# Attention probabilities: which engine divides the third and fourth row tile by their sums

## The chip, the cores and the metric

The kernel runs on one core of a Trainium2 chip. The core has five engines that run at the same time and wait for one another by semaphores: TensorE (PE, matrix products; its weight loads are listed as PEld), VectorE (DVE), ScalarE (ACT), GpSimd (POOL) and SyncE (SP), which issues most transfers. Each engine takes its own instructions strictly in order. SBUF is the working memory, PSUM the memory into which PE writes. The metric is the device time of one execution in microseconds; lower is better.

## The reference

Two layers run one after the other on x of 2 x 512 x 256 floats. The first is an attention in which an index selects 32 keys per row, with a mixture of experts beside it; the second is a state space scan with a sparse MLP beside it. What matters here is the end of the attention, for 16 heads of 128 and both batches:

```python
scores = jnp.einsum('bthd,btkd->bhtk', q, k_sel) * hd ** (-0.5)
scores = jnp.where(valid[:, None], scores, NEG)
p = jax.nn.softmax(scores, axis=-1)
o = jnp.einsum('bhtk,btkd->bthd', p, v_sel)
return o.reshape(B, S, H * hd) @ wo
```

The kernel computes the softmax over all earlier keys with the unselected ones masked: exponentials of a row, their sum, and the division of the row by the sum. The division is what the change speaks of.

## The kernel before

The attention stage goes through 32 heads (16 per batch), one per step. A head has 512 rows, which lie in four row tiles of 128 (j = 0 to 3). Row tile j has only the keys up to its own end, so it is 128 x 128, 128 x 256, 128 x 384 and 128 x 512 wide; `width(j)` says so. Products run as three fp32r products of a high and a low part (`matmul3`, L57 to L59), so each operand of a product is copied as a high part (by ACT or POOL) and then has a low part taken from it (by DVE or POOL).

Each engine has a function `step(h, u, before, now, after)` with its own work of one step in written order; nothing reorders it. A step works on three heads at once: `now` is head h, `before` is head h-1, `after` is head h+1. `u` and `v` name the two halves of the double buffers. `heads` (L1003 on) calls the steps: the first one by itself, then a loop of two steps per turn for each batch, and the last ones by themselves.

What a step does, in the names that the rows use:

- PE: `turn(h, j)` transposes the probabilities of row tile j, block by block (L1186, `ps<-ident,sc`, j+1 transpositions); `project` makes the next head's queries from `xnT` and `wq`; `weigh` multiplies the transposed probabilities of head h-1 with the values (`ps<-pT_h,v_h`); `score` makes the scores of head h+1 (`kT_h`, `qT_h`); `output` multiplies head h-1 with `wo` (`ps<-wo_h,oT_h`).
- ACT: `query` copies the projected queries out of PSUM (L1244); `exponential` makes the exponentials of one row tile in place in `sc`, with the row sum beside it (L1255); `turned` copies the transposed probabilities out of PSUM (L1248, `pT_h`); `weighed` copies the weighted values (L1261, `oT_h`).
- DVE: `query`, `turned` and `weighed` take the low parts (L1296, L1318, L1326); `masked` adds the selection's mask to the scores and takes the row's minimum (L1304, `sc`, `nmax`); `normalise` (L1311, L1313) takes the reciprocal of a row sum into `rrec` and multiplies the row tile by it in place.
- POOL splits the weights of the next heads and of the next layer, and gathers and adds the experts' outputs (indirect transfers).

A transposition of row tile j waits for two things: for the division (`pr_ready`) and for the low part that last used the same PSUM bank (`pt_lo`).

Of the kernel before, what the change touches and what calls it, by code (L numbers as in the profile page):

```python
# [66 lines left out]
def two_layers(nc, x, wq_idx, wk_idx, w_iw, wq, wk, wv, wo, w_router, e_weights,  # L67
# [30 lines left out]
    with ExitStack() as top:  # L98
# [844 lines left out]
        with ExitStack() as c:  # L943
# [39 lines left out]
            sc_ready = sem("a_sc_ready")  # L983
            exp_ready = sem("a_exp")
            r_ready = sem("a_r")
            pr_ready = sem("a_pr")
            pt_ps = sem("a_pt_ps")
            pt_hi = sem("a_pt_hi")
            pt_lo = sem("a_pt_lo")
# [29 lines left out]
            with nc.Block() as block:  # L1019
# [133 lines left out]
                def _(pe):  # L1153
# [26 lines left out]
                                kT_l[:, b * S:b * S + width(j)], True, True).then_inc(sc_ps, 1)  # L1180

                    def turn(h, u, j):
                        pe.wait_ge(pr_ready, TB * h + (j + 1))
                        pe.wait_ge(pt_lo, TB * h + (j + 1))
                        for n in range(j + 1):
                            last = pe.transpose(ps[:, PT0 + j % 2, n * P:(n + 1) * P],  # L1186
                                                pr[:, u, j, n * P:(n + 1) * P], ident[:, :])
                        last.then_inc(pt_ps, 1)
# [51 lines left out]
                @block.scalar  # L1240
                def _(act):
                    def query(h, u):
                        act.wait_ge(a_q_ps, h + 3)
                        act.activation(qT_h[:, u, :], ps[:, Q, :], ACT.Copy).then_inc(q_hi, 1)  # L1244

                    def turned(h, u, j):
                        act.wait_ge(pt_ps, TB * h + (j + 1))
                        act.activation(  # L1248
                            pT_h[:, u, 0:j + 1, j * P:(j + 1) * P],
                            ps[:, PT0 + j % 2, 0:width(j)].rearrange("p (c t) -> p c t", t=P),  # L1250
                            ACT.Copy).then_inc(pt_hi, 1)

                    def exponential(h, u, j):
                        act.wait_ge(sc_ready, TB * h + (j + 2 + 1))
                        act.activation(pr[:, u, j, 0:width(j)], sc[:, u, j, 0:width(j)],  # L1255
                                       ACT.Exp, bias=nmax[:, u, j:j + 1], scale=-1.0,
                                       accum_out=rowsum[:, u, j:j + 1]).then_inc(exp_ready, 1)

                    def weighed(h, u):
                        act.wait_ge(pv_ps, h + 1)  # L1260
                        act.activation(oT_h[:, u, :], ps[:, PV, :], ACT.Copy).then_inc(o_hi, 1)  # L1261

                    def step(h, u, before, now, after):
                        v = 1 - u
                        if now is not None:
                            turned(h, u, 0)
                        if after is not None:
                            query(h + 1, v)
                        if now is not None:
                            exponential(h, u, 3)  # L1270
                            turned(h, u, 1)
                        if before is not None:
                            weighed(h - 1, v)
                        if now is not None:
                            turned(h, u, 2)
                            turned(h, u, 3)
                        if after is not None:
                            exponential(h + 1, v, 0)
                            exponential(h + 1, v, 1)
                            exponential(h + 1, v, 2)  # L1280

                    heads(act, step)
                    act.wait_ge(al_in, 32)
                    act.activation(a_neg[:, :, :], a_neg[:, :, :], ACT.Exp).then_inc(s_a, 1)
                    norm_root(act, 0, norm2)

                @block.vector
                def _(dve):
                    dve.sem_inc(q_lo, 1)
                    dve.sem_inc(o_lo, 1)  # L1290
                    dve.sem_inc(sc_ready, 2)
                    dve.sem_inc(pt_lo, 2)

                    def query(h, u):
                        dve.wait_ge(q_hi, h + 1)
                        dve.tensor_tensor(qT_l[:, u, :], ps[:, Q, :], qT_h[:, u, :].bitcast(F32),  # L1296
                                          ALU.subtract).then_inc(q_lo, 1)

                    def masked(h, u, b, j):


                        dve.wait_ge(sc_ps, TB * h + (j + 1))
                        dve.sem_inc(stand, 1)
                        dve.tensor_tensor_reduce(  # L1304
                            sc[:, u, j, 0:width(j)], ps[:, S0 + j % 2, 0:width(j)],
                            index[:, b * TB + j, 0:width(j)], -SCALE, 3e38, ALU.add, ALU.min,
                            nmax[:, u, j:j + 1]).then_inc(sc_ready, 1)

                    def normalise(h, u, j):
                        dve.wait_ge(exp_ready, TB * h + (j + 1))  # L1310
                        dve.reciprocal(rrec[:, u, j:j + 1], rowsum[:, u, j:j + 1]).then_inc(r_ready, 1)  # L1311
                        dve.wait_ge(r_ready, TB * h + (j + 1))
                        dve.tensor_scalar(pr[:, u, j, 0:width(j)], pr[:, u, j, 0:width(j)],  # L1313
                                          rrec[:, u, j:j + 1], None, ALU.mult).then_inc(pr_ready, 1)

                    def turned(h, u, j):
                        dve.wait_ge(pt_hi, TB * h + (j + 1))
                        dve.tensor_tensor(  # L1318
                            pT_l[:, u, 0:j + 1, j * P:(j + 1) * P],
                            ps[:, PT0 + j % 2, 0:width(j)].rearrange("p (c t) -> p c t", t=P),  # L1320
                            pT_h[:, u, 0:j + 1, j * P:(j + 1) * P].bitcast(F32),
                            ALU.subtract).then_inc(pt_lo, 1)

                    def weighed(h, u):
                        dve.wait_ge(o_hi, h + 1)
                        dve.tensor_tensor(oT_l[:, u, :], ps[:, PV, :], oT_h[:, u, :].bitcast(F32),  # L1326
                                          ALU.subtract).then_inc(o_lo, 1)

                    def step(h, u, before, now, after):
                        v = 1 - u  # L1330
                        last = isinstance(h, int) and h == NB * H
                        if last:

                            norm_stats(dve, 0, norm2)
                        if now is not None:
                            normalise(h, u, 2)
                        if after is not None:
                            query(h + 1, v)
                        if now is not None:
                            turned(h, u, 0)  # L1340
                            turned(h, u, 1)
                            normalise(h, u, 3)
                        if before is not None:
                            weighed(h - 1, v)
                        if after is not None:
                            masked(h + 1, v, after, 0)
                        if now is not None:
                            turned(h, u, 2)
                        if after is not None:
                            masked(h + 1, v, after, 1)  # L1350
                        if now is not None:
                            turned(h, u, 3)
                        if after is not None:
                            normalise(h + 1, v, 0)
                            normalise(h + 1, v, 1)
                            masked(h + 1, v, after, 2)
                            masked(h + 1, v, after, 3)
                        if last:
                            norm_scale(dve, 0, norm2)
                        if closes(h, before):  # L1360

                            dve.wait_ge(y_sum, Y_STEPS * TB * (before + 1))
                            dve.wait_ge(wo_used, (before + 1) * H + 2)
                            for j in range(TB):
                                row = acc[:, before * TB + j, :]
                                dve.tensor_tensor(row, ps[:, WO0 + j // 2, (j % 2) * D:(j % 2 + 1) * D],
                                                  row, ALU.add).then_inc(s_res, 1)

                    heads(dve, step)
                    dve.wait_ge(s_a, 1)  # L1370
                    dve.tensor_scalar(a_neg[:, :, :], a_neg[:, :, :], -1.0, None, ALU.mult).then_inc(a_ready, 1)
# [694 lines left out]
```

## Time and profile before

| what | value |
|---|---|
| median of 3 runs | 778.99 us (778.28 to 781.51) |
| profiled execution | 774.52 us, of it 772.9 us span |
| PE busy over the span | 692.4 us (90%) |
| DVE busy | 584.3 us (76%) |
| ACT busy | 442.3 us (57%) |
| POOL busy | 302.9 us (39%) |
| L1313, the four products of all heads, DVE | 60.8 us in 128 instructions |

The span runs from the first to the last instruction of the profiled execution. A busy share counts an engine's instructions, without their waits; PE's matmuls are pipelined and their ends are modelled, so its busy share is not a measure of how full it is. The first transposition of the attention stage starts 290 us into the span, the last heads end at some 558 us. Ahead of that stage lie the selection and the experts, behind it the second layer.

### The profile page before, as it was taken

What the parts mean: (1) busy time and instruction counts of PE and PEld (TensorE: products, weight loads), DVE (VectorE), ACT (ScalarE), POOL (GpSimd) and SP (SyncE); (2) the same over time, 40 slices, a digit from 0 to 9 for tenths busy, and PEclk for the clock granted to TensorE, in tenths of its full rate; (3) what the DMA queues carried; (4) which work ended last, traced back from release to release, by engine and by line L of the source; (5) the groups of instructions that cost most, each with busy time, mean ns of one, the idle gap of its engine ahead of it and who ended that gap; (6) DMA issues with size and microseconds to landing.
All of it is one profiled execution on the core that took longest, in us unless ns stands there. A gap on an engine that the chain in (4) does not pass through costs nothing. (4 is left out here: it accounts for less than half of the span.)

```text
span 772.9 us, 14096 instructions
## 1 busy us (share of the span) xinstructions
PE 692.4 (90%) x3926; PEld 566.5 (73%) x3935; DVE 584.3 (76%) x1385; ACT 442.3 (57%) x994; POOL 302.9 (39%) x466
## 2 busy tenths in 40 slices
PE   3899999699999979999999899999775698989876
PEld 2788888366666657888888788888653487878765
DVE  6389998655555538888888789888842599989897
ACT  2276666322222226555665466666537698998973
POOL 6011174300100115666665454522140056555555
PEclk9999999899999999999999999999976799999999
DMA  7343363011111112222111111200000000000001
GB/s 246 103 158 129 128 240 127 21 42 41 51 45 41 40 56 77 68 68 68 55 55 49 35 54 41 57 27 27 0 1 0 1 1 1 2 1 1 1 1 55
DMA packets 34971, 42.80 MB, mean 55 GB/s; under 512 B 4721, under 2 KB 31153, under 8 KB 33905
## 3 DMA queue, kind: packets, MB, share of 16 engines
q1 hardware_dynamic: 32336, 35.21, 14.4%
q0 software_dynamic: 2592, 7.08, 2.7%
q8 instruction: 20, 0.33, 0.2%
q14 instruction: 23, 0.18, 0.1%
HBM read 33.10 MB, written 9.18 MB: 55 GB/s over the span
## 5 line engine op out<-in xcount | busy, mean ns | idle before, releaser
L1255 ACT ACTIVATE sc<-sc,nmax 128x128 f32<-128x128 f32 (+3 forms) x128 | 71.5, 559 | 48.0 <-DVE nmax L1304 47.9
L807 PE MATMUL ps<-ew,xT 128*128 x184 | 84.3, 602 | 0.7 <-ACT xT L840 0.4
L1923 DVE TENSOR_TENSOR_SCAN hs<-da,ps 128x512 f32<-128x512 f32 x64 | 74.8, 1203 | 0.0
L1248 ACT ACTIVATE pT_h<-ps 128x128 fp32r<-128x128 f32 (+3 forms) x128 | 55.0, 429 | 18.3 <-PE ps L1186 15.6
L1304 DVE CUSTOM_DVE_ANT_0 sc<-ps,index 128x128 f32<-128x128 f32 (+3 forms) x128 | 61.8, 485 | 4.5 <-PE ps L59 0.8
L64 POOL TENSOR_SCALAR wq_h<-wq_raw 128x256 fp32r<-128x256 f32 x48 | 19.9, 415 | 113.6 <-PE ps L59 63.2
L1318 DVE TENSOR_TENSOR pT_l<-ps,pT_h 128x128 fp32r<-128x128 f32 (+3 forms) x128 | 61.8, 485 | 3.3 <-ACT pT_h L1248 0.9
L1313 DVE TENSOR_SCALAR sc<-sc,rrec 128x128 f32<-128x128 f32 (+3 forms) x128 | 60.8, 475 | 4.6
L589 DVE SCALAR_TENSOR_TENSOR index<-irelu,small,index 128x128 f32<-128x128 f32 (+3 forms) x128 | 63.4, 553 | 0.8
L57 PE MATMUL ps<-xnT_h,wq_h 128*128 128x512 f32 x128 | 54.3, 424 | 8.6 <-POOL wq_l L437 3.8
L771 POOL DMA_DIRECT2D y_scratch<-e_y x22 | 12.0, 546 | 123.3 <-DVE e_y L870 123.3
L807 PEld LDWEIGHTS ps<-ew,xT 128*128 128x128 f32 x184 | 33.7, 193 | 35.1 <-issue 35.1
L565 ACT ACTIVATE irelu<-ps 128x128 f32<-128x128 f32 (+3 forms) x128 | 51.9, 437 | 11.2 <-PE ps L59 6.6
L1186 PE MATMUL ps<-ident,sc 128*128 128x128 f32 x320 | 56.7, 276 | 0.7 <-DVE sc L1313 0.6
L1679 PE MATMUL ps<-ident,xbt 128*128 128x128 f32 x256 | 40.0, 281 | 13.9 <-DVE hs L1923 13.9
L59 PE MATMUL ps<-xnT_h,wq_l 128*128 128x512 f32 x128 | 51.0, 398 | 0.0
L58 PE MATMUL ps<-xnT_l,wq_h 128*128 128x512 f32 x128 | 50.9, 398 | 0.0
L840 ACT ACTIVATE xT<-ps 128x256 f32<-128x256 f32 x23 | 8.8, 383 | 68.2 <-PE ps L797 68.2
L57 PE MATMUL ps<-kT_h,qT_h 128*128 128x128 f32 (+3 forms) x128 | 44.3, 346 | 2.8 <-DVE qT_l L1296 2.6
L817 PEld LDWEIGHTS ps<-ew,e_hT 128*128 128x128 f32 x184 | 34.9, 190 | 15.1 <-issue 11.5
L1679 PEld LDWEIGHTS ps<-ident,xbt 128*128 128x128 f32 x256 | 30.7, 144 | 20.6 <-issue 15.5
L817 PE MATMUL ps<-ew,e_hT 128*128 x184 | 43.6, 380 | 0.8 <-ACT e_hT L850 0.8
(249 smaller groups left out, 2171.3 us busy)
## 6 DMA issues: line engine op xcount, KB each, us to landing
ew<-in_L_experts SPq DMA_DIRECT2D x8, 1536.0 KB
wq_raw<-in_L_attn_wq SPq DMA_DIRECT2D x32, 128.0 KB, 2.2
wo_raw<-in_L_attn_wo SPq DMA_DIRECT2D x32, 128.0 KB, 2.2
slots_scratch<-zero_row SPq DMA_DIRECT2D x1, 2944.0 KB, 10.7
xg<-slots_scratch SPq DMA_DIRECT2D x23, 128.0 KB, 2.0
y_scratch<-e_y POOLq DMA_DIRECT2D x22, 128.0 KB, 2.0
wq_raw<-in_L_attn_wq_idx SPq DMA_DIRECT2D x16, 128.0 KB, 2.1
xg<-in_L_mlp SPq DMA_DIRECT2D x8, 256.0 KB, 2.8
```

What stands on the lines that cost most here:

```text
L57: pe.matmul(out, w_hi, x_hi, start=start, stop=False, **kw)
L589: dve.scalar_tensor_tensor(index[:, j, 0:width(j)], relu[:, j % NR, 0:width(j)], small[:, j, bass.ds(h, 1)], index[:, j, 0:width(j)], ALU. ...
L807: last = pe.matmul(ps[:, bank, :], xT[:, u, k, :], ewf[:, bass.ds(e * WE + (at + k * HE), HE)], start=k == 0, stop=k == KD - 1)
L817: last = pe.matmul(ps[:, 6 + u, 0:D], hT[:, u, c, :], ewf[:, bass.ds(e * WE + (DN0 + c * D), D)], start=c == 0, stop=c == HC - 1)
L1186: last = pe.transpose(ps[:, PT0 + j % 2, n * P:(n + 1) * P], pr[:, u, j, n * P:(n + 1) * P], ident[:, :])
L1248: act.activation(pT_h[:, u, 0:j + 1, j * P:(j + 1) * P], ps[:, PT0 + j % 2, 0:width(j)].rearrange("p (c t) -> p c t", t=P), ACT.Copy).then ...
L1255: act.activation(pr[:, u, j, 0:width(j)], sc[:, u, j, 0:width(j)], ACT.Exp, bias=nmax[:, u, j:j + 1], scale=-1.0, accum_out=rowsum[:, u, j ...
L1304: dve.tensor_tensor_reduce(sc[:, u, j, 0:width(j)], ps[:, S0 + j % 2, 0:width(j)], index[:, b * TB + j, 0:width(j)], -SCALE, 3e38, ALU.add ...
L1313: dve.tensor_scalar(pr[:, u, j, 0:width(j)], pr[:, u, j, 0:width(j)], rrec[:, u, j:j + 1], None, ALU.mult).then_inc(pr_ready, 1)
L1318: dve.tensor_tensor(pT_l[:, u, 0:j + 1, j * P:(j + 1) * P], ps[:, PT0 + j % 2, 0:width(j)].rearrange("p (c t) -> p c t", t=P), pT_h[:, u, ...
L1679: last = pe.transpose(ps[:, DB + k, m * P:(m + 1) * P], xbt[:, p % RB, m, k * P:(k + 1) * P], ident[:, :])
L1923: dve.tensor_tensor_scan(hs[:, p % RH, k, :], da[:, p % RD, k, :], ps[:, DB + k, :], 0.0, ALU.mult, ALU.add).then_inc(s_scan, 1)
```

## The change

The four products by the reciprocals of the row sums stood on DVE. Now the products of row tiles 0 and 1 stand there, and those of row tiles 2 and 3 on ACT, as a Copy with a scale per row. All four reciprocals stay on DVE. PE's transpositions wait for one of two semaphores, by the engine that divides their row tile.

```diff
-            pr_ready = sem("a_pr")
+            pr_ready = [sem("a_pr_dve"), sem("a_pr_act")]
...
                     def turn(h, u, j):
-                        pe.wait_ge(pr_ready, TB * h + (j + 1))
+                        pe.wait_ge(pr_ready[j // 2], 2 * h + (j % 2 + 1))
                         pe.wait_ge(pt_lo, TB * h + (j + 1))
...
+                    def normalise(h, u, j):
+                        act.wait_ge(r_ready, TB * h + (j + 1))
+                        act.activation(pr[:, u, j, 0:width(j)], pr[:, u, j, 0:width(j)], ACT.Copy,
+                                       scale=rrec[:, u, j:j + 1]).then_inc(pr_ready[1], 1)
+
...
                         if now is not None:
                             exponential(h, u, 3)
+                            normalise(h, u, 2)
                             turned(h, u, 1)
                         if before is not None:
                             weighed(h - 1, v)
                         if now is not None:
+                            normalise(h, u, 3)
                             turned(h, u, 2)
                             turned(h, u, 3)
...
                     def normalise(h, u, j):
                         dve.wait_ge(exp_ready, TB * h + (j + 1))
                         dve.reciprocal(rrec[:, u, j:j + 1], rowsum[:, u, j:j + 1]).then_inc(r_ready, 1)
+                        if j >= 2:
+                            return
                         dve.wait_ge(r_ready, TB * h + (j + 1))
                         dve.tensor_scalar(pr[:, u, j, 0:width(j)], pr[:, u, j, 0:width(j)],
-                                          rrec[:, u, j:j + 1], None, ALU.mult).then_inc(pr_ready, 1)
+                                          rrec[:, u, j:j + 1], None, ALU.mult).then_inc(pr_ready[0], 1)
```

ACT's queue in the second step of the loop, from the query of the next head to the last `turned`, before:

```order
L1244 ACTIVATE qT_h<-ps 128x512 [waits a_q_ps]
L1254 REGISTER_ALU
L1255 ACTIVATE sc,rowsum<-sc,nmax 128x512 [waits a_sc_ready]
L1247 REGISTER_ALU
L1248 ACTIVATE pT_h<-ps 128x2x128 [waits a_pt_ps]
L1261 ACTIVATE oT_h<-ps 128x512 [waits a_pv_ps]
L1248 ACTIVATE pT_h<-ps 128x3x128 [waits a_pt_ps]
L1248 ACTIVATE pT_h<-ps 128x4x128 [waits a_pt_ps]
```

and the same place now:

```order
L1244 ACTIVATE qT_h<-ps 128x512 [waits a_q_ps]
L1254 REGISTER_ALU
L1255 ACTIVATE sc,rowsum<-sc,nmax 128x512 [waits a_sc_ready]
L1261 ACTIVATE sc<-sc,rrec 128x384 [waits a_r]
L1247 REGISTER_ALU
L1248 ACTIVATE pT_h<-ps 128x2x128 [waits a_pt_ps]
L1266 ACTIVATE oT_h<-ps 128x512 [waits a_pv_ps]
L1261 ACTIVATE sc<-sc,rrec 128x512 [waits a_r]
L1248 ACTIVATE pT_h<-ps 128x3x128 [waits a_pt_ps]
L1248 ACTIVATE pT_h<-ps 128x4x128 [waits a_pt_ps]
```

The two products (`sc<-sc,rrec`) stand ahead of the second `turned` and behind `weighed`; both wait for reciprocals of DVE (`a_r`).

DVE's queue in the same step, from the reciprocal of the third row tile to `weighed`, before:

```order
L1311 RECIPROCAL rrec<-rowsum 128x1 [waits a_exp]
L1313 TENSOR_SCALAR sc<-sc,rrec 128x384 [waits a_r]
L1296 TENSOR_TENSOR qT_l<-ps,qT_h 128x512 [waits a_q_hi]
L1318 TENSOR_TENSOR pT_l<-ps,pT_h 128x128 [waits a_pt_hi]
L1318 TENSOR_TENSOR pT_l<-ps,pT_h 128x2x128 [waits a_pt_hi]
L1311 RECIPROCAL rrec<-rowsum 128x1 [waits a_exp]
L1313 TENSOR_SCALAR sc<-sc,rrec 128x512 [waits a_r]
L1326 TENSOR_TENSOR oT_l<-ps,oT_h 128x512 [waits a_o_hi]
```

and now:

```order
L1318 RECIPROCAL rrec<-rowsum 128x1 [waits a_exp]
L1303 TENSOR_TENSOR qT_l<-ps,qT_h 128x512 [waits a_q_hi]
L1327 TENSOR_TENSOR pT_l<-ps,pT_h 128x128 [waits a_pt_hi]
L1327 TENSOR_TENSOR pT_l<-ps,pT_h 128x2x128 [waits a_pt_hi]
L1318 RECIPROCAL rrec<-rowsum 128x1 [waits a_exp]
L1335 TENSOR_TENSOR oT_l<-ps,oT_h 128x512 [waits a_o_hi]
```

The two products are gone, the reciprocals keep their places: that of the fourth row tile (the second here) stands behind the low parts of the first two row tiles (`pT_l`), which wait for ACT's `turned` (`a_pt_hi`).

## Rows read from the trace of the kernel before

**Rows 1.** Stretches of one step each: length, busy us (instructions) per engine, clock.

```profile
core 0: us, PE busy (x) PEld busy (x) DVE busy (x) ACT busy (x) POOL busy (x), PEclk, DMA share, GB/s
517.26:525.23 7.97, 7.95 (x53) 7.11 (x52) 6.80 (x23) 5.02 (x14) 2.28 (x4) 1.00 0.11 33
452.71:460.91 8.20, 8.17 (x54) 7.15 (x53) 7.93 (x23) 5.03 (x14) 5.86 (x9) 1.00 0.24 64
```

**Rows 2.** Who waited for whom, PEld, 284 to 560 us: total us, times, longest.

```profile
PEld ps L57 <- issue: 11.5, 35, 2.1
PEld ps L57 <- POOL wq_l L437: 4.8, 3, 1.6
```

**Rows 3.** Instructions in time, one regular step: start, length, engine, line, what [idle before].

```profile
518.66 0.37 ACT L1248 ACTIVATE pT_h<-ps 128x256 fp32r<-128x256 f32 x1
...
519.07 0.42 DVE L1318 TENSOR_TENSOR pT_l<-ps,pT_h 128x256 fp32r<-128x256 f32 x1
...
519.41 0.15 DVE L1311 RECIPROCAL rrec<-rowsum 128x1 f32<-128x1 f32 x1
...
519.56 0.60 ACT L1261 ACTIVATE oT_h<-ps 128x512 fp32r<-128x512 f32 x1 [0.52 <-PE ps L59]
...
519.60 0.51 DVE L1313 TENSOR_SCALAR sc<-sc,rrec 128x512 f32<-128x512 f32 x1
...
519.70 0.51 PE L1186 MATMUL ps<-ident,sc 128*128 128x128 f32 x3
519.94 0.19 PEld L57 LDWEIGHTS ps<-kT_h,qT_h 128*128 128x128 f32 x1
...
520.19 0.69 DVE L1326 TENSOR_TENSOR oT_l<-ps,oT_h 128x512 fp32r<-128x512 f32 x1
...
520.41 0.60 PE L1186 MATMUL ps<-ident,sc 128*128 128x128 f32 x4
...
520.99 0.19 PEld L57 LDWEIGHTS ps<-wo_h,oT_h 128*128 128x128 f32 x1 [0.23 <-issue]
```

**Rows 4.** Groups by line and shape, ACT, whole span: count | busy us, mean ns.

```profile
L1797 ACT ACTIVATE xbt<-index,crow 128x256 f32<-128x256 f32 x64 | 28.8, 505 | 0.0
...
L1255 ACT ACTIVATE sc<-sc,nmax 128x512 f32<-128x512 f32 x32 | 22.9, 716 | 0.0
L1255 ACT ACTIVATE sc<-sc,nmax 128x384 f32<-128x384 f32 x32 | 19.8, 618 | 47.4 <-DVE nmax L1304 47.4
...
L1248 ACT ACTIVATE pT_h<-ps 128x512 fp32r<-128x512 f32 x32 | 19.2, 599 | 11.3 <-PE ps L1186 11.3
...
L1255 ACT ACT_TABLE_LOAD x1 | 1.3, 1283 | 0.0
```

**Rows 5.** Instructions in time, ACT, second layer: two scaled copies from SBUF merged.

```profile
640.97 0.92 ACT L1797 ACTIVATE xbt<-index,crow 128x256 f32<-128x256 f32 x2
```

**Rows 6.** Instructions in time, head 0 (291 to 296) and head 31 (546 on).

```profile
293.13 0.37 ACT L1248 ACTIVATE pT_h<-ps 128x256 fp32r<-128x256 f32 x1
...
294.71 0.66 PE L1186 MATMUL ps<-ident,sc 128*128 128x128 f32 x4
...
549.51 0.36 ACT L1248 ACTIVATE pT_h<-ps 128x256 fp32r<-128x256 f32 x1
...
550.43 0.49 DVE L1313 TENSOR_SCALAR sc<-sc,rrec 128x512 f32<-128x512 f32 x1
...
550.97 0.66 PE L1186 MATMUL ps<-ident,sc 128*128 128x128 f32 x4 [0.56 <-DVE sc L1313]
```

**Rows 7.** Instructions in time, DVE and POOL, the step with the long product.

```profile
452.41 1.50 DVE L1313 TENSOR_SCALAR sc<-sc,rrec 128x384 f32<-128x384 f32 x1
452.41 1.29 POOL L1104 TENSOR_TENSOR fw_l<-xg,fw_h 128x512 fp32r<-128x512 f32 x1
...
455.15 0.78 DVE L1313 TENSOR_SCALAR sc<-sc,rrec 128x512 f32<-128x512 f32 x1
```

## The prediction

> **What bounds the kernel now.** I read the page's busy shares first, then the table of stretches for the attention stage, the list of who waited for whom on TensorE, and last one step of the stage instruction by instruction. The stage works on 32 heads, one per step. A regular step takes 7.97 us, in which PE is busy 7.95, DVE 6.80 and ACT 5.02 [rows 1]; TensorE's granted clock is 1.00 there, its level of 2.4 GHz. So PE sets the step; DVE and ACT matter only where PE waits for them. The list names what PE's weight loads wait for: 11.5 us in 35 waits called "issue" at L57, one per step and some more, and 4.8 us in 3 waits for GpSimd's split weights [rows 2]. The step shows what the "issue" waits are [rows 3]: the first weight load of `output` stands 0.23 us idle at 520.99, and what it waits for is `oT_l` (DVE, 520.19 + 0.69 = 520.88). That in turn waits for ACT's `weighed` (519.56 + 0.60 = 520.16), and this one for PE's `weigh`. DVE's product for the fourth row tile (519.60 + 0.51 = 520.11) is done 0.08 us before `oT_h`, so it delays nothing: the fourth transposition starts at 520.41, in PE's own time. What the change takes from DVE is not on the path that sets the step. The question is what ACT's new instructions do to it.
>
> **What is removed.** Per step DVE loses two products, one of 384 and one of 512 elements per partition. The reciprocals stay. In the regular step this is worth nothing: after the shorter queue DVE still waits for `oT_h` at 520.16. Only where GpSimd lengthens the products does their time reach PE: at 452.41 one takes 1.50 us, beginning with a 1.29 us GpSimd instruction, and the next takes 0.78 us at 455.15 [rows 7]. That step takes 8.20 us [rows 1]; there are three of its kind, 3 x 0.23 = 0.7 us over regular ones. This the change gives back.
>
> **What is added, and its price.** No activation of before multiplies 384 or 512 elements from SBUF to SBUF with Copy. Nearest are the exponentials, which also go from SBUF to SBUF and take one operand per partition: 0.716 us at 512, 0.618 at 384. A Copy with a per-partition scale from SBUF takes 0.505 us at 256 elements, in line with these. Below lies the Copy out of PSUM, 0.599 at 512 [rows 4]. I take 0.72 and 0.62, and 0.60 as the lower end for the fourth tile. Consecutive activations overlap: two of 0.505 end 0.92 us after the first begins, so one frees the engine 0.09 us before its end [rows 5]. The Trainium skill, page "ScalarE: Activation LUTs", section "Rules for kernel authors", says to put a multiplication on VectorE rather than ScalarE. The rows agree on the price of the instruction: 0.51 us on DVE at 519.60 [rows 3] against 0.72 here, 0.21 more for each fourth tile; by that alone the sum would be 32 x 0.21 = 6.7 us, if it all lay on the path.
>
> **Where it falls in the step** [rows 3]. ACT's queue now holds, ahead of `turned` for the second tile (518.66 before), the product of the third tile: 0.62 - 0.09 = 0.53, say 0.52 us. Queued behind it is that `turned`, which moves to 519.18 and ends (0.37) at 519.55. `weighed` could start at 519.56 before and still can; its input decides. Behind `turned` waits DVE's `turned` (519.07 before): hop of 0.03 (520.16 to 520.19), so 519.58; the reciprocal of the fourth tile follows 0.34 later (519.07 to 519.41), at 519.92, and ends at 520.07. ACT takes it up 0.04 later, an estimate between the hops of 0.03 and 0.05 seen, at 520.11, when `weighed` has left ACT (520.06). The product of the fourth tile ends 0.72 later, at 520.83, and PE sees it 0.05 after that (550.92 to 550.97 [rows 6]): 520.88, where the transpositions started at 520.41 before. A stalled group of four takes 0.66 us (550.97), to 521.54. The weight load after a group of transpositions comes 0.27 before their end (519.94 against 519.70 + 0.51 = 520.21), at 521.27. It was 520.99. So the old wait for `oT_l` is swallowed, and a new, longer one takes its place two instructions earlier: **0.28 us per step** later.
>
> Does anything behind give it back? ACT's two last `turned`, the exponentials and DVE's masks all shift by at most the 0.47 us that the transposition shifts; the next step's first transposition needs the first row tile, still divided by DVE ahead of two masks that PE's last scores must precede, so it has room. After that PE runs its own queue again. Nothing returns the 0.28, as PE has no other idle time in the step.
>
> **The sum.** 30 steps (heads 1 to 30) x 0.28 = 8.4. The three steps that wait for GpSimd's weights (4.8 us [rows 2]) take their release from an output product two steps back, so one step's delay lies inside each wait: minus 3 x 0.28 = 0.8. The three steps that GpSimd disturbs give back 0.7. Head 0: the second `turned` on ACT goes from 293.13 to 293.65, ends 294.02; by the same chain the reciprocal ends at 294.54, the product at 295.30, and the transpositions start at 295.35 where they started at 294.71: 0.64. Head 31: `turned` from 549.51 to 550.03, then reciprocal to 550.92, product to 551.68, transpositions at 551.73 for 550.97, 0.76 later [rows 6]; no other work of PE is left there to hide it. Together 8.4 - 0.8 - 0.7 + 0.64 + 0.76 = **8.3 us**. Against the profiled execution, 774.52 us (span 772.9, and 1.6 around it), this is 782.8. The timed runs have their median at 778.99, 4.5 us above that execution; the same difference on it gives 787.3.
>
> **Bounds.** Low end: the fourth product costs 0.60 and not 0.72, so 0.16 per step: 27 x 0.16 - 0.7 + 1.1 = 4.7 us, 783.7. Were also the hops of 0.03 to 0.05 nothing (three of them, 0.12), 0.04 per step is left, about 1 us, 780. High end: a Copy from SBUF as far above the exponential as the Copy from PSUM is below it (0.12), and no overlap behind the third tile's product (0.09), so 0.49 per step: 27 x 0.49 - 0.7 + 1.8 = 14.3 us, 793.3.
>
> **The rivals.**
> *No difference:* the new wait only takes the place of the 0.23 us that PE already loses there. For this the fourth product would have to end by about 520.55, 0.28 sooner. Against it stand all activations of 512 elements, none under 0.599; it needs short hops as well. 779 to 782.
>
> *Faster:* DVE and GpSimd hinder each other, and fewer DVE products relieve both. For it speaks that the 1.50 us product begins and ends with GpSimd's instruction [rows 7]. Place: the three waits for GpSimd's weights and the three disturbed steps; price: 4.8 + 0.7 us if all of it goes, so 773.5. It decides only if ACT's new wait costs under 0.18 us per step, as otherwise 27 to 30 steps of it outweigh 5.5 us. Against it: the waits for weights come from GpSimd's own queue (splits and indirect transfers in a row), of which DVE's products are a small part. The Trainium skill, page "SBUF — State Buffer", section "Who interferes with whom", states that such VectorE and GpSimd instructions take a shared port pair in turn, the second wholly blocked; by that rule alone what can come back at 452.41 is the product's 1.50 less the 0.51 that even the longer one takes undisturbed, 0.99 us. The trace agrees there, and shows it in three steps only.
>
> *Much slower:* ACT becomes the bound. Its queue from `qT_h` to the fourth product is one chain (query, exponential, product, `turned`, `weighed`, product); if a Copy from SBUF is dearer than the exponential or overlaps nothing, the high end of the bounds is reached: 791 to 796.
>
> *A table load at each change between Exp and Copy:* two a step, 64 x 1.28 = 82 us. But Exp and Copy alternate on ACT already with one load in the stage [rows 4].
>
> **How the numbers follow.** Forecast 0.60 (783 to 790.5), no difference 0.18, much slower 0.15, faster 0.06, table loads 0.01. Half a per cent, 3.9 us, is about what a measurement of this kernel can tell. So slower 0.76, same 0.18, faster 0.06. The range of 8 in 10 takes in the upper part of "no difference" and most of "much slower": 780.5 to 793. Predicted: 787.3.
>
> **What would show it.** Right: regular steps of about 8.25 us; the fourth group of transpositions waits for ACT's product in nearly every step, 0.4 to 0.5 us, and the "issue" wait at `output` is gone; the new Copies take 0.62 and 0.72; DVE is some 1 us per step less busy. The three disturbed steps are like the others. Wrong: steps of 7.9 to 8.0 with the transpositions at their old place would mean that ACT's chain is shorter than counted; steps under 7.9, or no waits for GpSimd, would mean that relief of DVE counts; steps over 8.4, that ACT is the bound.

## The result, and the profile after

The changed kernel takes 787.97 us in the median (787.25 to 788.33); the kernel before took 778.63 beside it, four executions each. The ratio is 1.013, with a 95% interval of 1.0096 to 1.0164: 9.3 us slower, where 8.3 were forecast. The profiled execution took 788.33 us, 786.7 of it span.

The list of who waited for whom on TensorE in the attention stage (total us, times, longest), PE and then PEld:

```profile
PE ps L1186 <- ACT sc L1261: 12.3, 32, 1.0
...
PEld ps L1186 <- ACT sc L1261: 10.6, 19, 1.2
PEld ps L1186 <- issue: 9.1, 16, 0.6
PEld ps L57 <- issue: 4.6, 5, 2.1
PEld ps L57 <- POOL wq_l L437: 3.9, 3, 1.3
```

A transposition now waits for ScalarE's product (L1261 of the changed kernel, fourth row tile) in all 32 heads. The "issue" waits at L57 have gone from 35 to 5 [rows 2]: the old wait at `output` is no longer there. The groups of ScalarE's instructions (count | busy us, mean ns) give the two new prices:

```profile
L1261 ACT ACTIVATE sc<-sc,rrec 128x512 f32<-128x512 f32 x32 | 23.1, 723 | 0.6 <-DVE rrec L1318 0.6
...
L1261 ACT ACTIVATE sc<-sc,rrec 128x384 f32<-128x384 f32 x32 | 19.4, 605 | 0.0
```

Two consecutive steps as stretches, in the columns of [rows 1]:

```profile
515.91:524.19 8.28, 7.97 (x55) 7.11 (x54) 5.88 (x21) 6.06 (x17) 2.27 (x4) 1.00 0.10 32
524.19:532.52 8.33, 7.95 (x55) 7.09 (x54) 6.01 (x21) 6.04 (x17) 2.27 (x4) 1.00 0.10 31
```

The step is about 0.3 us longer with the same PE work at the same granted clock of 1.00 (2.4 GHz). DVE is busy 0.8 to 0.9 us less per step and ACT 1.0 more; neither fills it. One step in order of time:

```profile
529.15 0.60 ACT L1261 ACTIVATE sc<-sc,rrec 128x384 f32<-128x384 f32 x1
...
529.65 0.37 ACT L1248 ACTIVATE pT_h<-ps 128x256 fp32r<-128x256 f32 x1
530.04 0.60 ACT L1266 ACTIVATE oT_h<-ps 128x512 fp32r<-128x512 f32 x1
530.06 0.42 DVE L1327 TENSOR_TENSOR pT_l<-ps,pT_h 128x256 fp32r<-128x256 f32 x1 [0.59 <-ACT pT_h L1248]
...
530.18 0.51 PE L1186 MATMUL ps<-ident,sc 128*128 128x128 f32 x3
530.40 0.15 DVE L1318 RECIPROCAL rrec<-rowsum 128x1 f32<-128x1 f32 x1
530.59 0.72 ACT L1261 ACTIVATE sc<-sc,rrec 128x512 f32<-128x512 f32 x1
...
531.44 0.65 PE L1186 MATMUL ps<-ident,sc 128*128 128x128 f32 x4 [0.38 <-ACT sc L1261]
...
531.82 0.19 PEld L57 LDWEIGHTS ps<-wo_h,oT_h 128*128 128x128 f32 x1
```

Read it from the top: product of the third tile, `turned`, DVE's `turned` behind it (idle 0.59 for it), reciprocal, product of the fourth tile, and PE idle 0.38 for that. `weighed` (L1266) starts with no idle time ahead, as forecast. Over the 32 heads PE's wait is 0.38 us in the mean (12.3 in all), 0.31 to 0.41 in the heads between the first and the last, where the prediction's sign named 0.4 to 0.5.

### The profile page after: what moved, and what is told of

The parts are those of the page before. It is cut to its first block and busy times, and to the rows that moved or that the text cites. A ratio compares the mean times of both kernels' runs of the same rounds, so it can differ in the third digit from the quotient of the medians.

```text
span 786.7 us, 14104 instructions
## 1 busy us (share of the span) xinstructions
PE 698.4 (89%) x3934; PEld 570.0 (72%) x3935; DVE 549.7 (70%) x1321; ACT 475.9 (60%) x1058; POOL 300.3 (38%) x466
## 5 line engine op out<-in xcount | busy, mean ns | idle before, releaser
L1255 ACT ACTIVATE sc<-sc,nmax 128x128 f32<-128x128 f32 (+3 forms) x128 | 70.9, 556 | 40.5 <-DVE nmax L1311 40.5
L1186 PE MATMUL ps<-ident,sc 128*128 128x128 f32 x320 | 58.3, 281 | 12.3 <-ACT sc L1261 12.3
L57 PE MATMUL ps<-xnT_h,wq_h 128*128 128x512 f32 x128 | 54.4, 425 | 7.7 <-POOL wq_l L437 2.8
L1303 DVE TENSOR_TENSOR qT_l<-ps,qT_h 128x512 fp32r<-128x512 f32 x32 | 22.1, 692 | 48.8 <-ACT qT_h L1244 48.8
L1186 PEld LDWEIGHTS ps<-ident,sc 128*128 128x128 f32 x320 | 36.9, 141 | 25.6 <-ACT sc L1261 10.6
L1688 PE MATMUL ps<-ident,xbt 128*128 128x128 f32 x256 | 40.3, 282 | 13.9 <-DVE hs L1932 13.8
L57 PE MATMUL ps<-kT_h,qT_h 128*128 128x128 f32 (+3 forms) x128 | 44.8, 350 | 2.9 <-DVE qT_l L1303 2.6
```

What stands on the lines that cost most here:

```text
L57: pe.matmul(out, w_hi, x_hi, start=start, stop=False, **kw)
L1186: last = pe.transpose(ps[:, PT0 + j % 2, n * P:(n + 1) * P], pr[:, u, j, n * P:(n + 1) * P], ident[:, :])
L1688: last = pe.transpose(ps[:, DB + k, m * P:(m + 1) * P], xbt[:, p % RB, m, k * P:(k + 1) * P], ident[:, :])
```

## The experiments

In the diffs, whose lines are shortened, a minus is a line of the kernel that each text names first, a plus the experiment's. PE's wait for the quotients follows the split of the products in each kernel and isn't shown. Step lengths are distances between ScalarE's consecutive `oT_h`.

**Which of the two products costs.** From the changed kernel, ScalarE keeps the fourth product alone, then the third alone; VectorE does the other one.

```
 act:  exponential(h, u, 3)
-      normalise(h, u, 2)        # fourth only: this line goes
       turned(h, u, 1)
...
       weighed(h - 1, v)
-      normalise(h, u, 3)        # third only: this line goes
```

> Only the fourth row tile's product is on ScalarE, the third's is back on VectorE. Theory (a queue's place decides: the transposition waits for the end of ScalarE's chain): the second turned stays where it was, the reciprocal is early again, the product starts when weighed frees ScalarE, 0.50 us after weighed begins, and ends 0.72 us later; the fourth transpositions start 0.42 us later than before, the weight load of output 0.23 us. Regular steps 8.20 us, kernel 6 us slower than before (784 to 785). Rival (each product costs by its own time on ScalarE): 0.72 of 1.33 us of the work moved, so about 5 us slower, 783.6; the two lie too close in time, and the steps tell them apart.

Measured: 785.70 us, ratio 1.0079 (1.0053 to 1.0105), 6.9 us over the kernel before; steps of 8.17 to 8.28.

> Only the third row tile's product is on ScalarE, at the place that the change gave it; the fourth's is back on VectorE. Theory: the product delays ScalarE's second turned by 0.5 us, behind it VectorE's turned, the reciprocal and the fourth product, which ends 0.51 us later than before at 520.6 of the step shown, and VectorE's oT_l with it; output starts 0.36 us later, steps of 8.33 us, kernel 10 to 11 us slower, more than the whole change (789 to 790). Rival (price by the work moved): 0.61 of 1.33 us, about 4.3 us slower, 783.

Measured: 791.87 us, ratio 1.0169 (1.0130 to 1.0207), 13 us over it, 2 more than expected; steps of 8.28 to 8.46, and five of 8.5 to 8.9. The third product alone, less than half of the work that the change moves, costs more than the whole change: the two intervals overlap, but the steps are longer too, 8.28 and more for 8.23 to 8.37. The wait that this makes is VectorE's:

```profile
PEld ps L1186 <- DVE sc L1321: 9.3, 18, 1.9
...
PEld ps L57 <- issue: 9.0, 33, 2.2
```

Two products on ScalarE cost 9.3, one costs 6.9 and the other 13: the price doesn't follow the work. The third product on ScalarE delays `turned`, and behind that VectorE's fourth product and `oT_l`; with the fourth on ScalarE too, VectorE's queue is shorter there (read from the queues, not tested by itself).

**The same product at other places in ScalarE's queue.** Third product alone, VectorE does the fourth.

```
 act:  turned(h, u, 0)
+      normalise(h, u, 2)        # early
       query(h + 1, v)
       exponential(h, u, 3)
-      normalise(h, u, 2)        # the change's place
       turned(h, u, 1)
+      normalise(h, u, 2)        # late
       weighed(h - 1, v)
```

> Only the third row tile's product is on ScalarE, but ahead of the copy of the next queries, where ScalarE waits for TensorE 0.57 to 0.73 us in every step; the fourth's is on VectorE. Theory: the product lies in the wait, nothing of the chain moves, steps of 7.97 to 8.0 us, kernel within 1 us of before (778 to 779), the same work as in the run before this one. Rival (ScalarE's work itself costs): 4 us slower, 783. Rival (less work on VectorE pays): 1 to 5 us faster.

Measured: 783.17 us, ratio 1.0060 (1.0034 to 1.0087): 4.35 over the kernel before, outside the expectation. Regular steps are as before, 7.97 to 8.04, but for two (8.14 and 8.43). In time order, head 0 (ACT, DVE, POOL, PE):

```profile
291.94 0.61 ACT L1261 ACTIVATE sc<-sc,rrec 128x384 f32<-128x384 f32 x1
292.46 0.58 ACT L1244 ACTIVATE qT_h<-ps 128x512 fp32r<-128x512 f32 x1
...
294.38 1.52 POOL L1104 TENSOR_TENSOR fw_l<-xg,fw_h 128x512 fp32r<-128x512 f32 x1
...
294.57 1.61 DVE L1321 TENSOR_SCALAR sc<-sc,rrec 128x512 f32<-128x512 f32 x1
...
296.24 1.12 PE L1186 MATMUL ps<-ident,sc 128*128 128x128 f32 x4 [1.17 <-DVE sc L1321]
```

Here ScalarE isn't idle ahead of the query: the product holds its copy up by 0.5 us, VectorE's fourth product then falls beside a GpSimd instruction and takes 1.61 us, and PE waits 1.17. The next kernel leaves head 0 as it was before:

```
+      if not (isinstance(h, int) and h == 0):
           normalise(h, u, 2)    # early
```

> ScalarE divides only the third row tile, ahead of the query's copy, as in the run before with that place (783.2 us, 4.35 over the kernel before, with regular steps as long as before); but head 0 keeps its third product on VectorE. My theory says that the 4.35 us were lost at head 0 alone, where ScalarE isn't idle at that place (query copy 0.5 us late, a VectorE product of 1.61 us under a GpSimd instruction behind it, and a fallen granted clock after TensorE's wait): so 778 to 780, within 1.5 us of the kernel before. The rival, that the extra ScalarE work costs its time in every head or at the change of the batch, says 782 to 784, as without this exception.

Measured: 777.90 us, ratio 1.0010 (0.9989 to 1.0032), an interval that lies below that of the run without the exception, if only just. The loss was head 0's: PE's wait of 1.17 us, and behind it a fallen granted clock, 0.57 in the mean from 294 to 302 us of that profiled execution, where the kernel before shows 1.00.

> The kernel before, with the third row tile's product on ScalarE between the second turned and weighed, 0.5 us later in ScalarE's queue than in the change; the fourth product is VectorE's. In the step of the kernel before that was read, ScalarE is idle there for 0.52 us: the product would run from about 518.98 to 519.60, ahead of the third transpositions at 519.70, and leave weighed at its time (519.56). My theory, that only the place in the queue counts, says steps of 7.97 us and a time within 1.5 us of the kernel before, up to 1 us under it as the steps that GpSimd disturbs become regular. The rival, that a product on ScalarE costs its time wherever it stands, says 5 us or more over it.

Measured: 777.62 us, ratio 1.0006 (0.9980 to 1.0031), steps of 7.97 to 8.03; the three that GpSimd disturbs 8.08 to 8.16. A step of it in time:

```profile
518.41 0.61 ACT L1261 ACTIVATE sc<-sc,rrec 128x384 f32<-128x384 f32 x1
519.04 0.60 ACT L1266 ACTIVATE oT_h<-ps 128x512 fp32r<-128x512 f32 x1
...
519.18 0.51 PE L1186 MATMUL ps<-ident,sc 128*128 128x128 f32 x3
...
520.48 0.19 PEld L57 LDWEIGHTS ps<-wo_h,oT_h 128*128 128x128 f32 x1 [0.23 <-issue]
```

The same instruction with the same 0.6 us costs 13, 4.35 or nothing, by its place. In the trace's steps alone, from head 0's `oT_h` to head 31's and without the batch boundary, these prices are 10.6, 0.9 and 0 us on 240.7; the rest of the first two lies outside these steps. The old 0.23 us at `output` is back.

**Is ScalarE's load the bound?** The changed kernel, with the fourth quotient written where nobody reads it:

```
-  act.activation(pr[:, u, 3, ...], pr[:, u, 3, ...], ACT.Copy, scale=rrec[:, u, 3:4])
+  act.activation(sc[:, :, 0:2, 3 * P:S], pr[:, u, 3, ...], ACT.Copy, scale=rrec[:, u, 3:4])
```

> Both products on ScalarE at the places of the change, but the fourth's result goes to an unused part of the tile and the transpositions take the undivided row tile, waiting for its exponentials only (part left out: the division of the fourth row tile does not reach the output). Theory: ScalarE works as much as with the change, but nobody waits for its last product; the fourth transpositions are back at their place, steps of 7.97 us, kernel as before or up to 1 us faster (777.5 to 779). Rival (ScalarE is the bound, its queue is too full): steps of 8.2 to 8.3 as with the change, 787.

Measured: 779.57 us, ratio 1.0009 (0.9986 to 1.0031), steps of 7.96 to 8.02. With all of the change's work on ScalarE and the new wait gone, the loss is gone.

**The old wait at `output`, taken away.** VectorE's `oT_l` in two halves, `output` starting after the first; in the kernel before, then in the changed one.

```
 dve:
-  dve.tensor_tensor(oT_l[:, u, :], ps[:, PV, :], oT_h[:, u, :] ..., ALU.subtract).then_inc(o_lo, 1)
+  for half in (slice(0, S // 2), slice(S // 2, S)):
+      dve.tensor_tensor(oT_l[:, u, half], ps[:, PV, half], oT_h[:, u, half] ..., ALU.subtract).then_inc(o_lo, 1)
 pe, output:
-  pe.wait_ge(o_lo, h + 2)
   for j in range(TB):
+      if j % 2 == 0:
+          pe.wait_ge(o_lo, 2 * h + (3 + j // 2))
```

> The kernel before, in which VectorE computes the lower half of the weighted values (oT_l) in two pieces of 256 columns, so that output can start after the first. My theory says that the 0.23 us per step which TensorE loses at the first weight load of output is a wait for oT_l: the first piece would be there at about 520.6 of the step read, before TensorE is free (520.74), so steps take about 7.75 us instead of 7.97 and the time is 6 to 7 us under the kernel before, about 772. The rival, that the wait is something else (TensorE's own sequencer, as its label 'issue' says, or a weight load that waits for buffers), says no gain: within 1.5 us of the kernel before, or 1 to 3 us worse by the extra instruction on VectorE.

Measured: 775.82 us, ratio 1.0000 (0.9975 to 1.0026): no gain that can be told, against 6 to 7 us expected; in the trace the steps without the batch boundary add up to 238.8 us for 240.7. Most steps are 7.72 to 7.76 long, as expected, and the "issue" waits at L57 are 11 in place of 35: they were waits for `oT_l`. The gain went to four steps of 8.65 to 8.70 and one of 8.16; in the profiled execution also to the batch boundary (14.13 for 12.49 us), where the granted clock fell, of which more below. (The expectations below speak of five long steps.) One of the four:

```profile
383.90 1.56 POOL L1104 TENSOR_TENSOR fw_l<-xg,fw_h 128x512 fp32r<-128x512 f32 x1
...
384.14 1.53 DVE L1314 TENSOR_SCALAR sc<-sc,rrec 128x384 f32<-128x384 f32 x1
...
385.60 0.68 DVE L1297 TENSOR_TENSOR qT_l<-ps,qT_h 128x512 fp32r<-128x512 f32 x1
...
386.42 0.32 PE L57 MATMUL ps<-kT_h,qT_h 128*128 128x128 f32 x1 [0.46 <-DVE qT_l L1297]
```

VectorE's product begins 0.24 us after GpSimd's instruction and ends 0.21 after it (0.42 undisturbed); `qT_l` is late and PE waits. In the kernel before only three products took so long [rows 7], in this one seven of the third tile, and the second tile's took 0.76 in the mean of 30, for 0.43 before: a shorter step puts VectorE's and GpSimd's work at another offset. The seven are those that in the kernel before begin 0.5 us ahead of that instruction and take 0.63 to 0.65; its own three take 0.76 here. A shorter step isn't the only way there: with the unread quotient, at steps of 8.0, 23 of the 32 second products take over 0.7 us. The Trainium skill, "SBUF — State Buffer", section "Who interferes with whom", states that such instructions lock a shared port pair, whoever issues first, and that ScalarE waits for nobody. The trace agrees: the seven products end 0.22 us after GpSimd's instruction, and so do the three that begin 0.75 behind it; ScalarE's 64 products in the changed kernel have a longest of 725 ns.

> The changed kernel with the same split of oT_l. My theory says that the wait for oT_l no longer sets the step there, since the wait for ScalarE's fourth product stands two instructions ahead of it: steps stay at 8.25 to 8.35 us and the time within 1.5 us of the changed kernel, 786.5 to 789.5. The rival, that the loss of the change is still the old wait for oT_l made longer (weighed is later on ScalarE), says that the split gives its 6 to 7 us here too: about 781.

Measured: 788.02 us, ratio 1.0129 (1.0092 to 1.0167), the changed kernel's own; steps of 8.25 to 8.33. The old wait doesn't set the step any more: swallowed, as forecast.

**Combinations.** Early third product (not at head 0) with the two halves:

> Both together: the third product on ScalarE ahead of the query's copy, except for head 0, and oT_l in two pieces. If the two waits are independent, as the theory has it, the gain is that of the split alone or up to 1 us more, since VectorE has 0.4 us less to do per step: 771 to 773. If VectorE's queue is what makes oT_l late (the rival to the copy of weighed on ScalarE being late), the products taken from VectorE give 2 us or more beyond the split alone. If the extra ScalarE work costs its time in every head, 775 to 777.

Measured: 787.11 us, ratio 1.0137 (1.0096 to 1.0178), against all three expectations: 9.6 us slower, and in the last two thirds of the stage nearly all steps are 8.25 to 8.72. In time:

```profile
467.51 0.26 ACT L1254 ACTIVATE pT_h<-ps 128x128 fp32r<-128x128 f32 x1
...
467.84 0.62 ACT L1267 ACTIVATE sc<-sc,rrec 128x384 f32<-128x384 f32 x1
468.36 0.58 ACT L1250 ACTIVATE qT_h<-ps 128x512 fp32r<-128x512 f32 x1
...
468.97 0.69 DVE L1309 TENSOR_TENSOR qT_l<-ps,qT_h 128x512 fp32r<-128x512 f32 x1 [1.17 <-ACT qT_h L1250]
...
469.80 0.32 PE L57 MATMUL ps<-kT_h,qT_h 128*128 128x128 f32 x1 [0.17 <-DVE qT_l L1309]
```

ScalarE has no idle time ahead of the query here: VectorE's second product, beside GpSimd's split of the output weights, takes 0.78 us in the mean of 30 (0.43 before), and behind it the masks and ScalarE's exponential are late. So the product holds the query back, and PE waits for `qT_l`. That isn't all: in the longer steps PE waits for VectorE's fourth product as well, and over the stage nearly as long (totals with the stage's first and last waits):

```profile
PE ps L57 <- DVE qT_l L1309: 5.2, 18, 1.4
PE ps L1191 <- DVE sc L1328: 4.6, 10, 1.4
```

Two changes that alone cost nothing that can be told cost 9.6 us together: the waits weren't independent.

The next three have the two halves and, on ScalarE, the third product late, the second product behind the second exponential, or both:

```
 act:  exponential(h + 1, v, 0)
       exponential(h + 1, v, 1)
+      normalise(h + 1, v, 1)    # second
       exponential(h + 1, v, 2)
```

> The same place for the third product, and oT_l in two pieces. With the pieces alone most steps were 7.75 us long, but five of about 8.7 ate the gain: there VectorE's third product took 1.53 us beside a GpSimd instruction of 1.56 us, and the query's lower half came late. My theory says that without that product on VectorE these five steps are regular too: 5 x 0.9 = 4.5 us more than the pieces alone, so 771 to 773. The rival, that ScalarE has no room left in a step of 7.75 us, so that weighed is late and the gain of the pieces goes: 776 to 780.

Measured: 775.25 us, ratio 0.9980 (0.9958 to 1.0003). The long steps are gone (none over 8.11 but the three for GpSimd's weights), yet the gain is 2.0 us, in an interval that takes in none, and not 4.5 more than the halves alone. VectorE's second product still takes 0.66 us in the mean.

> oT_l in two pieces, and the second row tile's product (256 columns) on ScalarE behind the second exponential, where ScalarE is idle for 1.9 us of each step; the other three are VectorE's. In the run with the pieces alone that product took 0.79 us on VectorE in some steps beside GpSimd's split of the output weights, and 0.41 undisturbed. If that collision is what lengthens the steps after it, the time is 2 to 4 us under the pieces alone, 772 to 774; if the third product's 1.53 us is what counts, as my theory has it, the five long steps stay and the time is within 1.5 us of the pieces alone, 774.5 to 777.5.

Measured: 772.27 us, ratio 0.9934 (0.9901 to 0.9966): 5.0 us faster than before, what the rival expected. The long steps are gone here too, though VectorE still does the third product. In the step that answers to the long one above:

```profile
382.92 0.51 ACT L1265 ACTIVATE sc<-sc,rrec 128x256 f32<-128x256 f32 x1 [0.61 <-DVE rrec L1321]
...
383.72 1.10 POOL L1102 CAST fw_h<-xg 128x512 fp32r<-128x512 f32 x1 [0.16 <-issue]
...
384.40 0.63 DVE L1325 TENSOR_SCALAR sc<-sc,rrec 128x384 f32<-128x384 f32 x1
...
384.89 1.56 POOL L1104 TENSOR_TENSOR fw_l<-xg,fw_h 128x512 fp32r<-128x512 f32 x1
```

The third product now begins 0.49 us ahead of GpSimd's long instruction and takes 0.63; it ends 0.21 after the cast that GpSimd does before (384.82). That is its offset in the kernel before. So my theory that this product must leave VectorE falls: taking the second away, which collided in nearly every step, moved the third out of the collision.

> Both places (the second product behind the second exponential, the third behind the second turned) and oT_l in two pieces; VectorE keeps the first and the fourth. As the theory has it: like the third late with the pieces, 771 to 773, the second product adding under 1 us. If it is the best version, it should have steps of 7.75 us in all of the stage but the three that wait for GpSimd's weights. The rival: ScalarE, with 64 products more in a shorter step, is late for the third exponential or weighed: 776 to 780.

Measured: 772.16 us, ratio 0.9926 (0.9898 to 0.9954): 5.1 us faster, the second product adding 3.1 to the late third, where under 1 was expected. Regular steps are 7.70 to 7.92. The two last kernels can't be told apart, and both beat the kernel before and the changed one. In their traces the steps without the batch boundary add up to 234.8 and 234.4 us, with the halves and the late third product to 236.3, for 240.7 before and 248.6 in the changed kernel.

## Why the prediction was right, and where it was off

**The place.** Set on the third transpositions (530.18 for 519.70 [rows 3]: 10.48 later), the forecast chain and the step shown above stand so:

| event | forecast | measured |
|---|---|---|
| ScalarE's second `turned` | 529.66 | 529.65 |
| VectorE's `turned` | 530.06 | 530.06 |
| reciprocal | 530.40 | 530.40 |
| ScalarE's fourth product | 530.59 | 530.59 |
| fourth transpositions | 531.36 | 531.44 |
| weight load of `output` | 531.75 | 531.82 |

The prices 0.72 and 0.62 became 0.723 and 0.605. The Trainium skill, "ScalarE: Activation LUTs", section "What ACT_TABLE_LOAD costs", gives for one operand per partition 280 ns and 0.833 ns an element, so by estimate 0.706 and 0.600; the runs are 2 and 1% over it.

**A term that missed: the last hop.** The step named 0.05 us from ScalarE's product to PE. In the step shown it is 0.13 (531.31 to 531.44), and the steps alternate between 0.05 and 0.13. The forecast 0.28 per step measured 0.292, the mean of the 22 regular intervals (8.285 for 7.993).

**The sum.** The traces have these differences between the two kernels; the parts but head 0 are distances between `oT_h`, head 0's to head 31's:

| part | forecast | measured |
|---|---|---|
| 22 regular intervals | 6.2 | 6.4 |
| three disturbed by GpSimd | 0.14 | 0.4 |
| three that wait for GpSimd's weights | 0 | 0.07 |
| heads 30 and 31 | 1.04 | 1.03 |
| head 0 | 0.64 | 0.92 |
| batch boundary | 0.28 | 1.55 |

The three waits for weights absorbed the delay, as forecast. The disturbed steps gave back less: their share is 3 x 0.28 - 0.7. In head 31 the last group waits 1.00 us for ScalarE, for 0.56 on VectorE before [rows 6], and what `weigh` then waits is made up by the old wait at `output` that is gone:

```profile
563.41 0.66 PE L1186 MATMUL ps<-ident,sc 128*128 128x128 f32 x4 [1.00 <-ACT sc L1261]
...
565.48 0.19 PEld L57 LDWEIGHTS ps<-pT_h,v_h 128*128 128x128 f32 x1 [0.19 <-DVE pT_l L1327]
```

In head 0 the wait of the fourth transpositions is 0.65, the forecast 0.64; left out was that PE's last scores then wait 0.44 for VectorE's mask, 0.15 before. All parts but the boundary make 8.9 us; forecast 8.0 for them and 8.3 with it, timed 9.3 (7.5 to 12.8 by its interval). The two profiled executions differ by 13.8. Of the rest, 0.5 lies ahead of the stage and 1.4 behind it, and twice some 1.55 us go with the granted clock. At the batch boundary the four clearing matmuls, first of the changed kernel, then of the kernel before, wait equally long and run unequally:

```profile
439.90 3.52 PE L1161 MATMUL ps<-zero,ident 128*128 128x512 f32 x4 [2.27 <-DVE acc L1375]
```

```profile
433.45 1.99 PE L1161 MATMUL ps<-zero,ident 128*128 128x512 f32 x4 [2.27 <-DVE acc L1366]
```

The stretches around them, in the columns of [rows 1], the changed kernel's first:

```profile
432.00:438.00 6.00, 5.32 (x39) 4.63 (x37) 4.86 (x18) 4.37 (x13) 2.31 (x5) 1.00 0.04 15
438.00:446.00 8.00, 6.10 (x18) 3.70 (x19) 2.32 (x8) 1.74 (x5) 5.37 (x8) 0.79 0.23 66
```

```profile
431.50:439.50 8.00, 6.05 (x32) 4.60 (x32) 4.36 (x13) 2.77 (x8) 5.42 (x8) 1.00 0.23 66
```

The granted clock fell from 1.00 to a mean of 0.79 behind the same wait in one, and stayed at 1.00 in the other. At head 0 it fell too, ahead of ScalarE's first product (295.16) and so of any effect of the change; the changed kernel's stretch again first:

```profile
288.00:292.00 4.00, 3.60 (x14) 3.00 (x15) 2.38 (x11) 2.31 (x6) 1.46 (x3) 0.68 0.23 66
```

```profile
288.00:292.00 4.00, 3.85 (x21) 2.98 (x20) 2.95 (x13) 2.31 (x9) 1.47 (x4) 1.00 0.25 66
```

All profiled executions here, the two kernels' and the experiments', show both: in four the boundary takes 12.24 to 12.55 us, in the other ten 13.58 to 14.44. No kernel has two traces, but the timed executions show that the clock differs within one kernel and that its time follows: in 78 executions of the kernel before, beside the experiments and on three chips, the mean granted clock lies between 0.954 and 0.965, and those at 0.965 take 773.9 us in the mean (9 executions), those at 0.957 781.0 (5). The execution profiled before had 0.963, where the mean is 776.4 (15): that is a part of the 4.5 us by which it lay under its median. The changed kernel had 0.957 twice and 0.959 twice; it is 7.2 and 9.2 us slower than the kernel before at these. So the nearness of 9.3 to 8.3 is in part luck, and whether the change itself makes the falls more frequent stays open.

**The rivals.** *No difference* fell as its condition did: the fourth product ends 0.28 too late for it. (Copies of 512 elements out of PSUM go down to 0.597 in the mean, where the prediction says none under 0.599; it changes nothing.) *Much slower, ScalarE the bound*, fell with the unread quotient. *Table loads*: one at the exponentials (L1255), as before. *Faster, by less hindrance between VectorE and GpSimd*: in the changed kernel no VectorE product takes over 0.65 us, so the relief is there; in the three disturbed steps it gave back 0.5 us (3 x 0.292 less 0.41), for 0.7 forecast, and the new wait outweighs it. The prediction read the 1.50 us product [rows 7] as ending with GpSimd's instruction; it ends 0.21 after it. Its premise that the relief is confined to three steps held for the offset of the two queues there alone; with the halves it decided between no gain and 5 us.

## What to carry to other kernels

Price a moved instruction by its place in the new engine's queue: find what is queued behind it and which engine that releases; the same 0.6 us cost 13, 4.35 or 0 us here. An engine's idle time ahead of an instruction is room only as long as the wait behind it stays, so read it again after each change that shortens the step. And when a removed wait brings no gain, list the lengths of the steps one by one: the gain may stand in most of them and be lost to a collision in the others.

## What the hardware showed unexpectedly

VectorE's products and GpSimd's tensor instructions take turns, and the order decides: the third product, 0.42 us undisturbed, took 1.53 begun 0.24 behind GpSimd's 1.56 us instruction and 0.63 begun 0.49 ahead of it. Begun 0.24 or 0.75 behind, it ended 0.22 us after GpSimd's. And after the same 2.27 us of idle PE the granted clock fell in one profiled execution and not in another: four matmuls took 3.52 us and 1.99. Over whole executions of one kernel a mean granted clock of 0.957 or 0.965 went with 781.0 or 773.9 us.
